# A four-layer convolution network on one core: the loads of norms and the stores of the result of layer 1 go from SyncE's DMA queue to POOL's

## The chip, the cores and the metric

The kernel runs on one core of one Trainium2 chip. The metric is the device time of one execution in microseconds (us). The kernel before takes 2373.32 us, the median of three runs (2372.58 to 2376.8).

The engines go by short names: PE is TensorE, DVE VectorE, ACT ScalarE, POOL GpSimd and SP SyncE. SP computes nothing here; its queue waits on semaphores and issues DMAs, in the order of the program.

## The reference

Four layers, each with a residual around it: `x = x + layer(group_norm(x))`, on x of 8 images x 32 channels x 128 x 128, fp32. The change touches layer 1 and the passage to layer 2:

```python
# layer 1
xu = _unfold(x)                                  # the 9 taps of a 3x3 window: b c h w 9
n = jnp.sqrt(jnp.sum(xu * xu, axis=1))           # norm over the channels, per tap
op = jnp.tanh(n @ op_w.T + op_b).reshape(b, h, w, 9, 9)
x_op = jnp.einsum('bchwj,bhwjk->bchwk', xu, op)  # a 9x9 operator for each pixel
out = jnp.einsum('bchwk,ock->bohw', x_op + xu, wr) + bias
# layer 2 begins with the group norm of x + out
```

## The kernel before, in words

**Order of the layers.** All engines are programmed by hand: each runs its own list of instructions in program order and waits on semaphores. Layer 0 (a convolution) is followed by a stage of nine steps (`for h in range(B + 1)`) that finishes layer 0, normalises its result and writes two tensors to DRAM: `xcl`, the pixels, and `nimg`, the norms over the channels. In each step ACT and DVE normalise (L954, L1386), POOL copies the two edge columns (L1164, L1165), ACT squares (L980), DVE sums over channels (L1394), ACT takes roots (L989 to L991), and SP stores the results (L477, L498).

**Layer 1 in blocks.** The rows of all images form one list, cut into 22 blocks (`BLOCKS`) of 48 rows, the last of half the width (`columns_of(21)` is 2 in place of 4). For a block m:
- *fill*, 14 steps (`fill_op`, L723): PE multiplies `norms` with the matrix of the operator, ACT takes the tanh (L1034), DVE adds the unit operator (`add_delta`, L1416). The fill of block m + 1 runs between the pieces of block m (`FILL_AFTER`).
- *main*, 16 pieces i (`main_op`, L748): PE multiplies the pixels in `xs` with the operator; ACT (L1042) or DVE (L1438) brings the products from PSUM to SBUF. `xs` has two buffers e. Pieces 0 to 3 read e = 0, pieces 4 to 7 e = 1, and 8 to 11 and 12 to 15 the same two again for the other half of the row, so each buffer is loaded twice in a block. In the last block pieces 4 to 7 and 12 to 15 are left out.
- *mix*, two halves (`mix_op`, L764): one right after piece 8, the other right after piece 0 of the next block. DVE adds the bias (`mixed_out`, L1429) into `stag`, one buffer for both halves, which is stored to `l1_dram`. `mixed_out(m, 0)` first waits for the stores of block m - 1 (`l1_stored`).

**SP's queue in layer 1.** One list for everything: in step m of its loop, `norms_in(m + 2)` (8 loads, L446, after the fill of block m has ended), `layer1_out(m - 1)` (4 stores, L462, after `mixed_out(m - 1, 1)`), then four groups of `pixels_in` (8 loads each, L455), each after the four pieces that free its buffer: after piece 3 for piece 8, after 7 for 12, after 11 for piece 0 of the next block, after 15 for its piece 4. The norms of blocks 0 and 1 are loaded much earlier, in step h = 4 of the stage before. In step m = 20 SP also issues the first loads of layer 2: `x1_in(0)` and `l1_in(0)`, then `x1_in(1)` and `x1_in(2)`, once the norms and operators they overwrite are done with. After the loop come `layer1_out(21)` and `l1_in(1)` (L360).

**POOL.** After the edge copies of the eight steps (the last for h = 7) POOL has nothing to do in layer 1. Its next work is `tail_sum(0)` (L1179): for each quarter of an image it adds layer 1's result to x, as soon as `x1_in(0)` and `l1_in(0)` have landed. DVE's statistics of layer 2 (`tail_stats(0)`, L1203) take these quarters; they stand on DVE after the last `mixed_out`.

Of the kernel before, what the change touches and what calls it, by code (L numbers as in the profile page):

```python
# [11 lines left out]
B, C, H, W = 8, 32, 128, 128  # L12
# [18 lines left out]
PR, PC = 3, 4  # L31
PIX = PR * PC
LANES = (PR + 2) * (PC + 2)
PHASES = PC + 2
NU = W // PC
# [3 lines left out]
NROW = PHASES * NU  # L39
STEPS = TAPS * PIX  # L40
NV = 4
BLOCKS = -(-B * HP // (PR * 4 * NV))
FILL = 8
FILLS = -(-STEPS // FILL)
# [31 lines left out]
def columns_of(m):  # L76

    return min(NV, (B * HP // PR - 4 * NV * m) // 4)


def first_row(m, q):

    return PR * (4 * NV * m + columns_of(m) * q)
# [56 lines left out]
def four_layers(nc, x, conv0_w, conv0_b, bn_gamma, bn_beta, filt_x, filt_y, conv1_w, mix1_w, conv1_b, op_rows,  # L140
# [35 lines left out]
    with ExitStack() as ctx:  # L176
# [174 lines left out]
        def own_quads(m, f):  # L351

            return op_quads(m)[:, 2 * f:2 * f + -(-fill_steps(f) // 2), :, :]

        @block.sync
        def _(sp):
            def rows_in(tile, src, loaded):
# [78 lines left out]
            rows_in(yt[1], image(y_dram, 1), yt_loaded[1])  # L436
            rows_in(xt[1], image(x, 1), xt_loaded[1])

            def norms_in(m):

                n = columns_of(m)
                for g in range(4):
                    for t in range(2):
                        rows = bass.AP(tensor=nimg, offset=first_row(m, 2 * t + g % 2) * NROW, ap=[[NU, LANES], [PR * NROW, n], [1, NU]])
                        dst = norms[C * g:C * g + LANES, m % 2, t, 0:n * NU].rearrange("p (n u) -> p n u", u=NU)
                        sp.dma_start(dst, rows).then_inc(norms_loaded[m % 2], 16)  # L446

            def pixels_in(m, half, e):

                for q in range(4):  # L450
                    for j in range(2):
# [1 line left out]
                                      ap=[[NU * C, LANES], [C, HALF_U], [1, C]])  # L453
                        dst = xs[C * q:C * q + LANES, e, j, :, C * (q % 2):C * (q % 2) + C]
                        sp.dma_start(dst, src).then_inc(xs_loaded[e], 16)  # L455

            def layer1_out(m):

                n = columns_of(m)
                for q in range(4):  # L460
                    dst = bass.AP(tensor=l1_dram, offset=first_row(m, q) * C * W, ap=[[W, C], [C * W, PR * n], [1, W]])
                    sp.dma_start(dst, stag[C * q:C * q + C, 0:n, :, :].rearrange("p n a w -> p (n a) w")).then_inc(l1_stored, 16)  # L462

            for h in range(B + 1):
                if h + 2 < B:
# [19 lines left out]
                        place_tap(j)  # L485
                if h == 4:
                    sp.wait_ge(norm_stored[0], 16)
                    norms_in(0)
                    norms_in(1)
                    for sub in range(2):  # L490
                        pixels_in(0, 0, sub)
                if h == B - 1:
# [16 lines left out]
                rows_in(ld_first if t == 0 else ld[t == 1], layer1_image(t), ld_loaded[t % 2])  # L509

            for m in range(BLOCKS):
                if m + 2 < BLOCKS:
                    sp.wait_ge(fill_mm, FILLS * (m + 1))
                    norms_in(m + 2)
                if m:
                    sp.wait_ge(mix_out, 2 * m)
                    layer1_out(m - 1)
                for half in range(2):
                    for sub in range(2):
                        if m + half < BLOCKS and (sub == 0 or columns_of(m + half) == NV):  # L520
                            sp.wait_ge(main_mm, mains(m, 8 * half + 4 * sub + 4))
                            pixels_in(m + half, 1 - half, sub)
                if m == BLOCKS - 2:
                    sp.wait_ge(main_mm, MAINS * (BLOCKS - 1))
                    sp.wait_ge(l1_stored, 64 * (BLOCKS // 2))
                    x1_in(0)
                    l1_in(0)
                    sp.wait_ge(fill_mm, FILLS * BLOCKS)
                    x1_in(1)
                    x1_in(2)  # L530
            sp.wait_ge(mix_out, 2 * BLOCKS)
            layer1_out(BLOCKS - 1)
            l1_in(1)
            sp.wait_ge(l1_stored, 64 * BLOCKS)

# [609 lines left out]
        def _(pool):  # L1145
# [15 lines left out]
            for h in range(B):  # L1161
# [4 lines left out]
                if h == B - 2:  # L1166
                    pool.wait_ge(x1_stored[0], 16 * (B // 2))
                    nc.gpsimd.memset(w_op, 0.0).then_inc(op_zero, 1)

            def quarter(tile, q):  # L1170
                return tile[:, QC * q:QC * q + QC, :]

# [468 lines left out]
```

## Time and profile before

| | us |
|---|---|
| median of the runs | 2373.32 (2372.58 to 2376.8) |
| the profiled execution | 2379.39 |
| its span, first to last instruction | 2377.6 |
| PE busy | 1984.7 (83%) |
| DVE busy | 1207.3 (51%) |
| ACT busy | 1137.8 (48%) |
| POOL busy | 185.8 (8%) |

The profiled execution is 6.07 us (0.26%) longer than the median; 1.8 us of its time lie outside the span. Instructions that only issue a DMA are not counted as busy. In the chain of work that ended last, SP's issues stand as SPq. In the timeline, successive instructions of one line and engine are merged, so a piece there can hold waits. A start is counted from the first instruction of the span, and the figure in brackets is the idle time of the engine just before, with what ended it.

### The profile page before, as it was taken

The numbers are of one execution on the slowest core, as the hardware profiler recorded it, in microseconds if no ns is written. First come the engines' busy times: TensorE is split into PE (matmuls) and PEld (weight loads), VectorE is DVE, ScalarE is ACT, GpSimd is POOL, SyncE is SP. The second block draws the span as 40 slices with busy tenths as digits, with TensorE's granted clock in tenths as the row PEclk, the third lists the DMA queues.
The fourth block names the chain that finished last, engine by engine and source line by source line (L and its number), as shares of the span: only waits on it lengthen the run. The fifth ranks groups of instructions, "written<-read, shape, count | busy, mean of one in ns | idle before, by whom it ended". The sixth has DMA issues, their size and how long they took to land.

```text
span 2377.6 us, 85390 instructions
## 1 busy us (share of the span) xinstructions
PE 1984.7 (83%) x38916; PEld 1407.6 (59%) x38916; DVE 1207.3 (51%) x2300; ACT 1137.8 (48%) x1986; POOL 185.8 (8%) x131
## 2 busy tenths in 40 slices
PE   3787599999997899989898999995468888886966
PEld 2454344444444777777777777773365655655766
DVE  3455234444445555555555555552376666542535
ACT  0111335666664655555565555552466667741210
POOL 1000000000001000000000000001323333120000
PEclk9888799999998999999999999997768989985755
DMA  6766735669545334444443444446335653296798
GB/s 134 190 155 137 142 72 142 161 161 214 165 126 175 62 63 81 70 70 82 70 81 64 83 68 81 68 79 186 78 120 153 170 161 112 73 198 196 163 290 254
DMA packets 610284, 306.13 MB, mean 129 GB/s; under 512 B 418236, under 2 KB 586054, under 8 KB 602566
## 3 DMA queue, kind: packets, MB, share of 16 engines
q1 hardware_dynamic: 599376, 283.93, 51.8%
q10 hardware_dynamic: 10560, 16.93, 2.9%
q8 instruction: 295, 4.83, 0.9%
q14 instruction: 53, 0.43, 0.1%
HBM read 172.28 MB, written 128.54 MB: 127 GB/s over the span
## 4 chain that ended last, share of the span: by engine, by line
PE 65%; SPq 9%; DVE 7%; ACT 7%; DMA 6%; issue 5%; ACTq 0%; POOL 0%; DVEq 0%
PE ps L644 12%; PE ps L685 12%; PE ps L764 11%; PE ps L692 7%; PE ps L723 7%; PE ps L748 6%; SPq L455 5%; DMA arena<-xcl 4%; ACT arena L954 3%; PE ps L803 3%; SPq L360 2%; ACT arena L1042 2%; DVE arena L1494 1%; PE ps L825 1%; PE ps L885 1%
## 5 line engine op out<-in xcount | busy, mean ns | idle before, releaser
L1416 DVE TENSOR_TENSOR arena<-arena 128x1024 f32<-128x1024 f32 (+1 forms) x308 | 350.6, 1160 | 236.3 <-ACT arena L1034 235.6
L748 PE MATMUL ps<-arena 62*64 62x108 f32 x11008 | 339.8, 257 | 89.3 <-DMA arena<-xcl 56.5
L748 PEld LDWEIGHTS ps<-arena 62*64 62x64 f32 x11008 | 292.4, 134 | 129.9 <-issue 33.8
L1034 ACT ACTIVATE arena<-ps 128x1024 f32<-128x1024 f32 (+1 forms) x308 | 297.4, 982 | 144.5 <-PE ps L723 144.1
L1042 ACT COPY arena<-ps 128x864 f32<-128x864 f32 x258 | 222.3, 880 | 265.3 <-PE ps L764 240.2
L723 PE MATMUL ps<-arena 63*64 63x128 f32 (+1 forms) x9504 | 325.8, 270 | 25.8 <-ACT arena L1034 13.4
L954 ACT ACTIVATE arena<-arena,nmr,rstd 128x128 f32<-128x128 f32 x752 | 295.2, 512 | 31.9 <-DVE nmr L1230 31.9
L685 PE MATMUL ps<-arena 128*128 128x512 f32 x640 | 289.2, 598 | 15.3 <-ACT arena L968 15.3
L723 PEld LDWEIGHTS ps<-arena 63*64 63x64 f32 x9504 | 280.3, 135 | 32.6 <-issue 17.0
L764 PE MATMUL ps<-arena 64*64 64x384 f32 (+1 forms) x3168 | 262.7, 478 | 1.5 <-issue 1.5
L685 PEld LDWEIGHTS ps<-arena 128*128 128x128 f32 x640 | 120.8, 190 | 168.7 <-issue 168.7
L644 PE MATMUL ps<-arena 32*32 32x512 f32 x4608 | 177.2, 672 | 37.1 <-issue 29.1
L764 PEld LDWEIGHTS ps<-arena 64*64 64x64 f32 x3168 | 145.9, 134 | 92.9 <-issue 30.0
L644 PE MATMUL ps<-arena,w_conv 32*32 32x512 f32 x4608 | 179.4, 651 | 12.2 <-DVE arena L1529 6.7
L692 PE MATMUL ps<-arena 128*128 128x512 f32 x384 | 176.3, 594 | 0.0
L644 PEld LDWEIGHTS ps<-arena 32*32 32x32 f32 x4608 | 107.2, 109 | 100.5 <-issue 67.9
L1203 DVE BATCH_NORM_STATS2 st<-arena 128x6 f32<-128x128 f32 x768 | 156.2, 276 | 2.2
L1179 POOL TENSOR_TENSOR arena<-arena 128x1024 f32<-128x1024 f32 x32 | 83.4, 2636 | 929.3 <-DMA arena<-l_dram 928.8
L1429 DVE TENSOR_SCALAR arena<-ps,bias 128x192 f32<-128x192 f32 x172 | 60.0, 411 | 187.7 <-PE ps L764 187.7
L1374 DVE TENSOR_TENSOR arena<-arena 128x512 f32<-128x512 f32 x64 | 47.3, 740 | 160.5 <-ACT arena L973 159.8
L644 PEld LDWEIGHTS ps<-arena,w_conv 32*32 32x32 f32 x4608 | 79.2, 108 | 83.5 <-issue 54.4
L692 PEld LDWEIGHTS ps<-arena 128*128 128x128 f32 x384 | 72.0, 189 | 89.2 <-issue 87.7
(135 smaller groups left out, 1825.7 us busy)
## 6 DMA issues: line engine op xcount, KB each, us to landing
arena<-xcl SPq DMA_DIRECT2D x688, 60.0 KB, 2.7
x_dram<-arena SPq DMA_DIRECT2D x16, 2048.0 KB, 7.3
arena<-x_dram SPq DMA_DIRECT2D x16, 2048.0 KB, 15.5
arena<-l_dram SPq DMA_DIRECT2D x32, 1024.0 KB, 13.7
xcl<-arena SPq DMA_DIRECT2D x8, 3072.0 KB, 10.9
arena<-in_x SPq DMA_DIRECT2D x32, 512.0 KB, 10.0
y_dram<-arena ACTq DMA_DIRECT2D x64, 256.0 KB
arena<-in_x SPq DMA_DIRECT2D x16, 1024.0 KB, 16.1
```

Of the source, the lines that this page charges most:

```text
L455: sp.dma_start(dst, src).then_inc(xs_loaded[e], 16)
L644: m = pe.matmul(ps[C * j:C * j + C, bank + g, :], weights[C * g:C * g + C, dy, dx, :], tile[C * g:C * g + C, r:r + CR, dx:dx + W], start=t ...
L685: m = pe.matmul(ps[:, n % 2, :], circ[:, d, :], yp[h % 2][:, 4 * n:4 * n + 4, 4 - d:4 - d + W], start=d == 0, stop=d == 4)
L692: m = pe.matmul(ps[:, 2 + n % 2, :], circ[:, 5 + d, :], yp[h % 2][:, 4 * n:4 * n + 4, 4 - d:4 - d + W], start=d == 0, stop=d == 2)
L723: mm = pe.matmul(ps[T2 * t:T2 * t + T2, fill_bank(f) + e, i:sub * n:sub], w_op[T2 * e:T2 * e + C + LANES + 1, FILL * f + sub * e + i, :], ...
L748: mm = pe.matmul(ps[T2 * j:T2 * j + T2, bank + t, STEPS * uu:STEPS * uu + STEPS], xs[T2 * t:T2 * t + C + LANES, e, j, u, :], own[T2 * t:T2 ...
L764: mm = pe.matmul(ps[T2 * t:T2 * t + T2, MIX_BANK + j, 0:n // 2 * HALF_U * PIX], w_mix[T2 * j:T2 * j + T2, kk, :], ysb[T2 * j:T2 * j + T2, ...
L954: m = nc.scalar.activation(tile[:, c], src[:, c], ACT.Identity, scale=rstd[:, gn.slot + n % 2, c:c + 1], bias=nmr[:, gn.slot + n % 2, c:c ...
L1034: nc.scalar.activation(own, raw_op, ACT.Tanh).then_inc(fill_tanh, 1)
L1042: nc.scalar.copy(ysb[:, :, e, u:u + UG, :].rearrange("p t u s -> p t (u s)"), ps[:, bank:bank + 2, 0:UG * STEPS]).then_inc(main_out_a, 1)
L1203: m = nc.vector.bn_stats(st[:, c, :], tile[:, c, :])
L1416: nc.vector.tensor_tensor(own, own, d, ALU.add).then_inc(op_done, 1)
```

## The change

POOL issues the norm loads and the stores of layer 1; SP keeps the pixel loads and the first loads of layer 2. `norms_in` takes the engine as an argument. POOL's new list stands behind its edge copies and ahead of `tail_sum`: the norms of blocks 0 and 1, then for each block the norms of m + 2 and the stores of m - 1, at last the stores of block 21. On SP, `l1_in(1)` now waits for the stores of the first 21 blocks, not for `mixed_out(21, 1)`. The number, shape and destination of all DMAs stay as they were.

```diff
+        def norms_in(eng, m):
...
+                    eng.dma_start(dst, rows).then_inc(norms_loaded[m % 2], 16)
...
                 if h == 4:
                     sp.wait_ge(norm_stored[0], 16)
-                    norms_in(0)
-                    norms_in(1)
                     for sub in range(2):
                         pixels_in(0, 0, sub)
...
             for m in range(BLOCKS):
-                if m + 2 < BLOCKS:
-                    sp.wait_ge(fill_mm, FILLS * (m + 1))
-                    norms_in(m + 2)
-                if m:
-                    sp.wait_ge(mix_out, 2 * m)
-                    layer1_out(m - 1)
                 for half in range(2):
...
-            sp.wait_ge(mix_out, 2 * BLOCKS)
-            layer1_out(BLOCKS - 1)
+            sp.wait_ge(l1_stored, 64 * (BLOCKS - 1))
             l1_in(1)
             sp.wait_ge(l1_stored, 64 * BLOCKS)
...
+            pool.wait_ge(delta_ready, 1)
+            pool.wait_ge(norm_stored[0], 16)
+            norms_in(pool, 0)
+            norms_in(pool, 1)
+            for m in range(BLOCKS):
+                if m + 2 < BLOCKS:
+                    pool.wait_ge(fill_mm, FILLS * (m + 1))
+                    norms_in(pool, m + 2)
+                if m:
+                    pool.wait_ge(mix_out, 2 * m)
+                    layer1_out(m - 1)
+            pool.wait_ge(mix_out, 2 * BLOCKS)
+            layer1_out(BLOCKS - 1)
+
             def quarter(tile, q):
                 return tile[:, QC * q:QC * q + QC, :]
```

## Rows read from the trace of the kernel before

**Rows 1.** The page: the chain that ended last, share of the span by line.
```profile
PE ps L644 12%; PE ps L685 12%; PE ps L764 11%; PE ps L692 7%; PE ps L723 7%; PE ps L748 6%; SPq L455 5%; DMA arena<-xcl 4%; ACT arena L954 3%; PE ps L803 3%; SPq L360 2%; ACT arena L1042 2%; DVE arena L1494 1%; PE ps L825 1%; PE ps L885 1%
```
**Rows 2.** The waits of SP's queue: what waited for what, us, times, longest.
```profile
SPq L455 <- PE ps L748: 245.8, 78, 9.7
```
**Rows 3.** The waits of all engines: PE on the pixel loads.
```profile
PE ps L748 <- DMA arena<-xcl: 56.5, 29, 23.1
```
**Rows 4.** Timeline of PE: waits ahead of piece 0 (first, last of 20).
```profile
812.49 0.97 PE L748 MATMUL ps<-arena 62*64 62x108 f32 x32 [1.08 <-DMA arena<-xcl]
...
1628.79 1.72 PE L748 MATMUL ps<-arena 62*64 62x108 f32 x32 [1.33 <-DMA arena<-xcl]
```
**Rows 5.** Timeline of PE: waits ahead of piece 8 (first, last of 8).
```profile
793.41 0.97 PE L748 MATMUL ps<-arena 62*64 62x108 f32 x32 [0.36 <-DMA arena<-xcl]
...
1529.52 0.97 PE L748 MATMUL ps<-arena 62*64 62x108 f32 x32 [0.50 <-DMA arena<-xcl]
```
**Rows 6.** Timeline of PE, last block: the wait for its second pixels.
```profile
1663.00 1.72 PE L748 MATMUL ps<-arena 62*64 62x108 f32 x32 [23.14 <-DMA arena<-xcl]
```
**Rows 7.** Timeline of SP's queue: one block, then the last.
```profile
1104.45 3.67 SPq L446 DMA_DIRECT2D arena<-nimg  x8
1109.66 2.64 SPq L462 DMA_DIRECT2D l_dram<-arena  x4
...
1638.54 15.69 SPq L462 DMA_DIRECT2D l_dram<-arena  x4
1654.28 6.56 SPq L455 DMA_DIRECT2D arena<-xcl  x8
```
**Rows 8.** Lines L446, L462, L455: duration of an issue, ns min/median/max.
```profile
L446 SPq DMA_DIRECT2D arena<-nimg x176: 337/414/5077, 563.2 to 1557.3; - x176
L462 SPq DMA_DIRECT2D l_dram<-arena x88: 307/472/14304, 821.6 to 1677.7; - x88
L455 SPq DMA_DIRECT2D arena<-xcl x688: 315/471/2342, 575.5 to 1660.4; - x172
```
**Rows 9.** Groups of instructions: POOL's copy of the other edge column, mean ns.
```profile
L1165 POOL COPY arena<-arena 128x992 f32<-128x992 f32 x8 | 11.3, 1415 | 0.0
```
**Rows 10.** DMA issues: KB each, median us from issue to landing.
```profile
arena<-nimg SPq DMA_DIRECT2D x168, 15.0 KB, 1.7
```
**Rows 11.** Timeline of POOL, from the stage before layer 1 to layer 2.
```profile
751.93 1.01 POOL L1165 COPY arena<-arena 128x992 f32<-128x992 f32 x1
1647.79 9.22 POOL L1179 TENSOR_TENSOR arena<-arena 128x1024 f32<-128x1024 f32 x4 [894.85 <-DMA arena<-l_dram]
```
**Rows 12.** Timeline of all engines, the start of layer 1.
```profile
743.62 3.69 PE L723 MATMUL ps<-arena 63*64 63x128 f32 x64 [0.28 <-DVE sd L1223]
...
757.32 1.28 ACT L1034 ACT_TABLE_LOAD   x1
```
**Rows 13.** Waits of ACT: an instruction without a tile, a table load, behind a wait.
```profile
ACT L939 <- PE ps L644: 48.2, 1, 48.2
```
**Rows 14.** The chain that ended last, the passage to layer 2.
```profile
1639.93 14.30 SPq L462
...
1675.61 0.74 DVE arena L1429 x2
1676.35 6.20 DVE st L1203 x32
```
**Rows 15.** Timeline of DVE in blocks 8 and 9: both halves of the result.
```profile
1108.24 1.39 DVE L1429 TENSOR_SCALAR arena<-ps,bias 128x192 f32<-128x192 f32 x4 [3.52 <-PE ps L764]
...
1129.49 1.39 DVE L1429 TENSOR_SCALAR arena<-ps,bias 128x192 f32<-128x192 f32 x4 [3.51 <-PE ps L764]
```
**Rows 16.** Timeline of PE: the last fill step and the wait ahead of piece 0.
```profile
1097.11 0.62 PE L723 MATMUL ps<-arena 63*64 63x128 f32 x16
...
1100.52 0.97 PE L748 MATMUL ps<-arena 62*64 62x108 f32 x32 [1.26 <-DMA arena<-xcl]
```
**Rows 17.** Groups: DVE's addition of the unit operator, mean ns.
```profile
L1416 DVE TENSOR_TENSOR arena<-arena 128x1024 f32<-128x1024 f32 (+1 forms) x308 | 350.6, 1160 | 236.3 <-ACT arena L1034 235.6
```

More of the change, by code:

```diff
@@ L353, in own_quads @@
             return op_quads(m)[:, 2 * f:2 * f + -(-fill_steps(f) // 2), :, :]
+        def norms_in(eng, m):
+            n = columns_of(m)
+            for g in range(4):
+                for t in range(2):
+                    rows = bass.AP(tensor=nimg, offset=first_row(m, 2 * t + g % 2) * NROW, ap=[[NU, LANES], [PR * NROW, n], [1, NU]])
+                    dst = norms[C * g:C * g + LANES, m % 2, t, 0:n * NU].rearrange("p (n u) -> p n u", u=NU)
+                    eng.dma_start(dst, rows).then_inc(norms_loaded[m % 2], 16)
         @block.sync
@@ L437, in _ @@
             rows_in(xt[1], image(x, 1), xt_loaded[1])
[L439 to L446, printed above, removed]
             def pixels_in(m, half, e):
@@ L455, in pixels_in @@
                         sp.dma_start(dst, src).then_inc(xs_loaded[e], 16)
[L457 to L462, printed above, removed]
             for h in range(B + 1):
@@ L1168, in _, with layer1_out @@
                     nc.gpsimd.memset(w_op, 0.0).then_inc(op_zero, 1)
+            def layer1_out(m):
+                n = columns_of(m)
+                for q in range(4):
+                    dst = bass.AP(tensor=l1_dram, offset=first_row(m, q) * C * W, ap=[[W, C], [C * W, PR * n], [1, W]])
+                    pool.dma_start(dst, stag[C * q:C * q + C, 0:n, :, :].rearrange("p n a w -> p (n a) w")).then_inc(l1_stored, 16)
+            pool.wait_ge(delta_ready, 1)
[11 more added lines that the diff above has]
+            layer1_out(BLOCKS - 1)
             def quarter(tile, q):
```

## The prediction

> **What bounds the kernel now.** I read four views. The chain that ended last [rows 1] gives SP's pixel issues 5% of the span and their landing 4%. That looks like a queue that sets the pace, but it doesn't say that the queue is *late*. The waits of SP's queue do: 78 of the groups of pixel loads, of 22 x 4 less the few that the last blocks lack, found SP idle and waiting for PE to free the buffer [rows 2]. So the norms and stores ahead of them had been issued by then. A queue that waits for its consumer gains nothing from less work.
>
> The waits of the engines give the most that the relief can bring: PE stood 56.5 us for pixels, 29 times, the longest 23.1 [rows 3]. The timeline splits them. Twenty come ahead of piece 0 of a block [rows 4], 28.6 us together. Their group is issued after piece 11, and between it and the stores lie two groups of pixels; no norm or store precedes it closely. Eight come ahead of piece 8 [rows 5], 4.7 us together; their group does stand behind norms and stores. One is the last block's [rows 6], 23.14 us. A block takes (1628.79 - 812.49) / 20 = 40.8 us [rows 4].
>
> **The change part by part.**
>
> *What SP is rid of.* In one block 8 norm loads (3.67 us) and 4 stores (2.64 us) [rows 7]. The stores end at 1109.66 + 2.64 = 1112.30, and the next pixel group begins at about 1112.7, when piece 3 is done: just in time. Where norms ran longer, piece 8 paid. Of its 4.7 us I give back half, -2.4, since the stores still share the DMA engines with these pixels (bounds 0 and -4.7).
>
> *The last block.* The fourth store of block 20 could not be issued for 14.30 us, the longest issue of its line [rows 8], because 8 MB of layer 2's loads (by their shapes in the code, three of 2 MB and two of 1 MB) had been issued just ahead; the pixels stand behind it and are issued from 1654.28 to 1660.84 [rows 7], and PE goes on at 1663.00. Without the stores the pixels reach that same full queue themselves, at about 1639.9, and the 8 MB still lie ahead of them. I take the first two as accepted early, so the last leave 1.5 us sooner: -1.5. Bounds: 0, and the whole 14.3.
>
> *Price of an issue on POOL.* The trace has none. SP's takes 0.41 us (norms) and 0.47 us (stores) by the median; the longest of a pixel load is 2.34 us [rows 8]. These are the bounds. POOL's own work of the smallest kind near it, an edge copy, takes 1.4 us in the mean [rows 9], in the middle between them: I take c = 1.4 us, for norms and stores alike. The landing I take as SP's, 1.7 us [rows 10]. A block then costs POOL 12 x 1.4 = 16.8 us of 40.8; it has no other work there.
>
> The Trainium skill, "DMA: Bandwidth & Descriptors", section "Specifications", puts the first byte of a DMA issued from GpSimd at about 1 us and of one from SyncE at about 0.6 us. By that difference alone on top of SP's issue times, the sum would be about +7 us and not the +18 below; no run here shows it yet.
>
> *The start of layer 1.* The norms of block 0 used to lie in SBUF long before. Now they are behind POOL's last edge copy, which ends at 751.93 + 1.01 = 752.94 [rows 11]. Eight issues take 8c = 11.2, the landing 1.7: 765.8. Before, PE did the first two fill steps from 743.62 in 3.69 us (one is 1.85), and ACT began its tanh with a table load at 757.32 [rows 12]. That load follows a wait: the one of L939 stood 48.2 us for PE [rows 13]. So ACT begins at 765.8 + 1.85 = 767.7 and not 757.3: +10.4, or 8c - 0.8 in general. The fill of block 0 is a ring of PE, ACT and DVE behind it and moves whole. ACT's squares and roots, until 757.3, still hide the first of POOL's work; without that cover the delay would be counted from 752.94 and be 14.7. The norms of block 1 follow, 11.2 us more; they cost nothing, since the fill of block 1 begins after the whole fill of block 0, and up to 11.2 if it did not.
>
> *The end of layer 1.* POOL's additions `tail_sum(0)` ran at 1647.79 for 9.22 us [rows 11], inside PE's last wait, and were done long before DVE wanted them. Now they stand behind the stores of block 21, which wait for the last `mixed_out`, at 1675.61 + 0.74 = 1676.35. DVE took the statistics right there, 6.20 us [rows 14]. Now come four stores 4c = 5.6, the additions 9.2, and the last quarter of the statistics 1.55: 16.4 in place of 6.2, +10.2 (4c + 4.6 in general). From there a chain of short steps leads on, with nothing in it that waits for data, so nothing absorbs this. `l1_in(1)` is issued earlier, but `tail_sum(1)` was not late before: 0. `l1_in(2)` follows the additions and comes some 10 us later, with more than that to spare.
>
> *Steady state.* A store must land before the next half of the result needs `stag`: 1108.24 + 1.39 to 1129.49, so 19.9 us [rows 15], and four stores with landing take about 8. The norms for m + 2 have over half a block. Both cost 0 until an issue takes over 4 us; then DVE's `mixed_out`, and behind it the mix and fill steps that share its PSUM bank, would wait. One collision is new: POOL may start the norms when the last fill step ends, at 1097.7, while the pixels of piece 0 are still landing until 1100.52 [rows 16]. That is two of 15 KB beside eight of 60 KB (30 lanes x 16 columns x 128 B), 30/480 of some 3 us, 0.2 us a block at most; I take 0.05, so +1.0 for 21 blocks (0 to +4).
>
> **Sum.** +10.4 + 10.2 - 1.5 - 2.4 + 1.0 = +17.7 us, 2379.39 to 2397.1 for the profiled execution. That one is 6.07 us above the median of the runs; on the median it makes 2373.32 + 17.7 = 2391.0 us. With c at its bounds, 12c + 3.7 for the start and end gives +8.9 to +31.8, less 2.9: 2379 to 2402. The measurement can tell about 0.2%, 4.7 us, from no change.
>
> **The rivals.**
>
> *Cheap issues, no measurable change (0.13).* POOL issues at SP's price, 0.47: 12 x 0.47 + 3.7 = 9.3 at the two ends. If all of piece 8's waits go and the last block gains 1.5, with the collision +1.0: 9.3 - 4.7 - 1.5 + 1.0 = +4.1, 2377.4 us. For it: 15 KB is little to describe. Against: POOL takes over 1 us even for a plain copy.
>
> *Faster, by the last block (0.09).* If the pixels of block 21 are accepted at 1640 and pass the 8 MB, the 14.3 us go, and with piece 8's 4.7 there is 19.0 to set against 12c + 3.7. It breaks even at c = 1.27 and shows as faster below 0.88; at c = 0.47 it gives 9.3 - 19.0 = -9.7, 2363.6 us. For it: the blocked instruction is a store that leaves SP. Against: the loads that block it stay on SP, ahead of the pixels.
>
> *Slower still, POOL in DVE's way (0.20).* DVE's addition of the unit operator reads two tiles of SBUF, 1.16 us each, 14 a block [rows 17]. If POOL, while it makes up a DMA, holds what DVE needs for its second tile, 16.8 of 40.8 us are taken, and 6 of 14 additions wait 0.7 us on average. ACT already keeps each waiting 0.77 us (236.3 / 308), so most is absorbed; with one a block on the path it costs 21 x 0.7 = 15 us, 2406 us. The same end is reached if an issue takes 2.5 us or more. The Trainium skill, "SBUF — State Buffer", section "SBUF: two separate sides", says that VectorE and GpSimd share a pair of ports, and that a VectorE instruction of two-port mode keeps GpSimd from writing its descriptors, while one with two SBUF inputs conflicts only with a GpSimd operation that reads SBUF. By that rule the additions here would pass; no run here shows it yet.
>
> **How the numbers follow.** The forecast has the rest, 0.58. It and the slower rival lie above +0.2%: 0.78. Same is 0.13 and faster 0.09. The forecast's own range is 2379 to 2402; the range runs from 2375, which takes in most of the cheap case, to 2408, past the slower rival's middle.
>
> **What would show it.** Right: the first tanh at about 768, and `tail_sum(0)` after the last `mixed_out` with DVE's statistics waiting for it; POOL's issues near 1.4 us; the block still about 40.8 us with PE's waits ahead of piece 0 unchanged; the pixels of the last block blocked in place of the store. Wrong: a last wait of PE well under 20 us, a block shorter than 40 us, or issues of 0.5 us on POOL. A block of 42 us or more, with DVE's L1416 longer than 1.16 us, would speak for the slower rival.

## The result and the profile after

The kernel after takes 2406.86 us (median of 4 runs, 2403.98 to 2416.23), the kernel before 2375.06 us beside it (median of 4, 2372.58 to 2381.54). The difference of the medians is 31.8 us, where +17.7 us was forecast; the ratio is 1.0122, 95% interval 1.0096 to 1.0149, so **slower by 23 to 35 us**, 29 in the middle. The direction held, and so did the wide range (2375 to 2408); the forecast's own range from the bounds of c (2379 to 2402) and its size did not.

The profiled execution is the longest of the four, 2416.23 us, 36.8 us above the profiled one of before (2379.39 us). Sums over the two traces are made against these 36.8 us. What the timed rounds say (repeated executions of both kernels, from which the ratios come) is told apart from them.

From the page of the kernel after: the span; busy time by engine; the queue that POOL feeds; DVE's addition of the unit operator among the groups. The last two rows are from the list of its DMA issues.

```profile
span 2414.4 us, 85391 instructions
...
PE 1994.7 (83%) x38916; PEld 1413.4 (59%) x38916; DVE 1211.5 (50%) x2300; ACT 1137.7 (47%) x1986; POOL 342.5 (14%) x395
...
q0 software_dynamic: 11200, 19.57, 3.9%
...
L1421 DVE TENSOR_TENSOR arena<-arena 128x1024 f32<-128x1024 f32 (+1 forms) x308 | 349.9, 1160 | 254.5 <-ACT arena L1018 254.1
...
arena<-nimg POOLq DMA_DIRECT2D x168, 15.0 KB, 3.0
l_dram<-arena POOLq DMA_DIRECT2D x84, 192.0 KB, 3.8
```

The change does what it says: norms (L362) and stores are POOL's now, on a queue of its own. **An issue costs POOL about 0.6 us, not 1.4** (the rows by line follow). The additions of DVE, L1421, last 1160 ns as in [rows 17]: the issues of POOL do not hold them up. The landing of the norms rose from 1.7 us [rows 10] to 3.0. The same 19.57 MB also go in other pieces: SP's queue (q1) has 57712 packets less than before (599376 to 541664), POOL's has 11200.

The issues themselves, by line: duration in ns, least, median and longest.

```profile
L362 POOL DMA_DIRECT2D arena<-nimg x176: 575/584/819, 747.6 to 1564.1; - x176
...
L1159 POOL DMA_DIRECT2D l_dram<-arena x88: 567/617/645, 823.4 to 1698.1; - x88
```

Set beside [rows 8], POOL is dearer by the median (0.58 for 0.41 us, 0.62 for 0.47) but steady: none of its issues in this trace was held up, where SP's longest were 5 and 14 us.

The waits of SP's queue, the row that answers to [rows 2]:

```profile
SPq L455 <- PE ps L732: 432.8, 82, 13.6
```

SP now waits 433 us for PE where it waited 246. The relief came as more idle time on a queue that was not late.

### Where the time went, by stretches

The columns are worked out from starts in the timelines: from the last pair of edge copies to piece 0 of block 0; from there to the last block's wait for pixels; that wait; from its end to the end of the last `mixed_out`; from there to the end of the span. One profiled execution each, in us. The kernels below the second line are the experiments.

| kernel | copies to piece 0 | blocks | last wait | wait to `mixed_out` | to the end | span |
|---|---|---|---|---|---|---|
| before | 26.2 | 862.7 | 23.1 | 13.4 | 701.3 | 2377.6 |
| after | 32.8 | 875.7 | 22.8 | 19.1 | 718.2 | 2414.4 |
| before, again | 26.0 | 872.0 | 24.1 | 13.3 | 704.8 | 2385.1 |
| norms early | 25.7 | 882.0 | 22.1 | 19.3 | 716.6 | 2412.0 |
| sum first | 33.1 | 871.7 | 23.1 | 18.9 | 703.3 | 2399.1 |
| sum of image 1 held | 33.1 | 872.9 | 23.9 | 18.2 | 711.6 | 2403.0 |
| norms later in a block | 32.8 | 871.7 | 22.2 | 19.5 | 717.7 | 2406.8 |
| both ends mended | 25.8 | 879.7 | 24.2 | 19.6 | 704.4 | 2394.6 |
| stores alone | 25.7 | 873.1 | 24.2 | 19.5 | 701.1 | 2383.8 |
| norms alone | 25.7 | 872.1 | 23.0 | 13.6 | 700.5 | 2381.2 |
| all three mended | 25.7 | 872.2 | 23.5 | 13.3 | 707.3 | 2379.6 |
| image load held | 33.8 | 870.8 | 22.3 | 13.8 | 712.3 | 2395.8 |
| before, x later | 25.8 | 864.3 | 12.1 | 14.5 | 705.2 | 2368.7 |
| mended, x later | 25.8 | 868.0 | 12.4 | 14.2 | 705.4 | 2368.2 |

After against before: +6.6 at the start, +13.0 in the blocks, -0.3 in the last wait, +5.7 behind it, +16.9 to the end, and -5.2 ahead of the copies, where the programs are the same (that start moves by 13 us over all these traces). That is the 36.8 us. The blocks and the stretch to the end also differ by 9 and 4 us between two traces of the kernel *before*, so differences of that size need timed rounds.

**The start.** Timeline of the kernel after, POOL, SP's queue, ACT and PE, up to piece 0:

```profile
746.68 1.02 POOL L1149 COPY arena<-arena 128x992 f32<-128x992 f32 x1
747.64 9.48 POOL L362 DMA_DIRECT2D arena<-nimg  x16
747.77 0.32 SPq L470 DMA_DIRECT2D xcl<-arena  x1
...
752.07 1.28 ACT L1018 ACT_TABLE_LOAD   x1
759.76 4.22 PE L707 MATMUL ps<-arena 63*64 63x128 f32 x96 [21.67 <-DMA arena<-nimg]
...
761.80 1.02 ACT L1018 ACTIVATE arena<-ps 128x1024 f32<-128x1024 f32 x1 [8.44 <-PE ps L707]
...
778.56 0.97 PE L732 MATMUL ps<-arena 62*64 62x108 f32 x32 [2.44 <-DVE arena L1421]
```

From the end of the last copy, 747.70, to PE's first fill step 12.1 us pass; 12.9 were forecast. But two errors meet in that sum. Eight issues take 8 x 0.58 = 4.7 us and not 11.2. And the first norms do not land in 1.7 us; the chain that ended last shows their landing:

```profile
751.93 7.69 DMA arena<-nimg
```

7.7 us. SP had issued a 3 MB store (L470) just beside these loads; that the store held them is likely, but no run here moved it. ACT loaded its table at 752.07, *while* it waited, and was not behind the wait as the forecast had it. Its first tanh comes 14.1 us after the copies, where before it came at 757.32 + 1.28 = 758.60, 5.7 after 752.94 [rows 11, 12]: +8.4. The ring of block 0 then runs with three fill steps in hand and gives 1.8 back: +6.6.

**The last block.** Timeline of PE, and of SP's queue, in the kernel after:

```profile
1654.33 20.56 SPq L455 DMA_DIRECT2D arena<-xcl  x8
1674.93 34.19 SPq L369 DMA_DIRECT2D arena<-l_dram  x4
1677.09 1.72 PE L732 MATMUL ps<-arena 62*64 62x108 f32 x32 [22.83 <-DMA arena<-xcl]
...
1683.81 1.37 PE L732 MATMUL ps<-arena 62*64 62x108 f32 x44 [0.32 <-ACT arena L1026]
...
1687.61 1.34 PE L732 MATMUL ps<-arena 62*64 62x108 f32 x20 [2.43 <-issue]
...
1690.15 5.21 PE L748 MATMUL ps<-arena 64*64 64x192 f32 x72 [1.20 <-issue]
```

With no store ahead of them, the pixels reach the full queue themselves: one of their eight issues takes 12.15 us in the chain of this stretch, and PE waits 22.83 us where it waited 23.14 [rows 6]. What follows is new. The group of 64 matmuls at 1683.81 is broken in two, with 2.43 us between in which PE waits for no semaphore that the profile shows, and the mix step takes 5.21 us. Before, those groups were:

```profile
1669.41 1.75 PE L748 MATMUL ps<-arena 62*64 62x108 f32 x64 [0.32 <-ACT arena L1042]
...
1672.39 3.16 PE L764 MATMUL ps<-arena 64*64 64x192 f32 x72 [1.23 <-issue]
```

Busy time by stretch, of the kernel after. The columns are us, then PE, PEld, DVE, ACT and POOL with their instructions, the granted clock, the DMA share and GB/s:

```profile
1682.50:1685.20 2.70, 2.36 (x84) 1.90 (x77) 0.74 (x2) 2.02 (x3) 0.00 (x0) 1.00 1.07 218
1685.20:1687.60 2.40, 0.00 (x0) 0.00 (x0) 0.00 (x0) 1.81 (x2) 0.00 (x0) 0.99 0.06 10
1687.60:1690.10 2.50, 1.34 (x20) 1.01 (x19) 1.06 (x1) 0.00 (x0) 0.00 (x0) 0.50 0.00 0
1690.10:1695.40 5.30, 5.21 (x72) 4.29 (x72) 0.00 (x0) 0.00 (x0) 0.00 (x0) 0.60 0.01 3
```

And of the kernel before, the step that answers to the last of these:

```profile
1672.40:1675.60 3.20, 3.15 (x72) 2.80 (x72) 0.00 (x0) 0.23 (x1) 0.00 (x0) 1.00 0.02 5
```

The DMA engines are full until 1685.2, with `l1_in(1)`, which is issued at 1674.93 and no longer waits for the last `mixed_out`. PE stops at 1685.18. After this gap, 2.4 us without a matmul, the granted clock stands at 0.50, the lower of the two levels (1.2 GHz), and the mix step runs at 0.60 in the mean where it ran at 1.00. The term of 5.7 us is the gap (2.4), the broken group (1.37 + 1.34 - 1.75 = 1.0), the mix step (5.21 - 3.16 = 2.05), and 0.3 ahead of them.

**The end.** Timeline of the kernel after, from the last `mixed_out` on:

```profile
1695.43 0.74 DVE L1434 TENSOR_SCALAR arena<-ps,bias 128x192 f32<-128x192 f32 x2 [5.38 <-PE ps L748]
1696.46 2.25 POOL L1159 DMA_DIRECT2D l_dram<-arena  x4 [40.80 <-DVE arena L1434]
1698.73 18.43 POOL L1184 TENSOR_TENSOR arena<-arena 128x1024 f32<-128x1024 f32 x8
1707.99 1.65 DVE L1208 BATCH_NORM_STATS2 st<-arena 128x6 f32<-128x128 f32 x8 [0.65 <-POOL arena L1184]
...
1711.08 6.24 DVE L1217 TENSOR_TENSOR dev<-st,mu 128x32 f32<-128x32 f32 x2
```

And of the kernel before:

```profile
1683.98 0.33 DVE L1212 TENSOR_TENSOR dev<-st,mu 128x32 f32<-128x32 f32 x2
...
1690.96 18.70 POOL L1179 TENSOR_TENSOR arena<-arena 128x1024 f32<-128x1024 f32 x8 [33.94 <-DMA arena<-l_dram]
```

As forecast, DVE's statistics wait for `tail_sum(0)`, which stands behind the last stores: they end 13.5 us after `mixed_out` and not 6.2 [rows 14], +7.3 where +10.2 was forecast with the dearer issue. What was not forecast is the last row. POOL's eight additions are `tail_sum(0)` *and* `tail_sum(1)` in one run until 1717.16, and two subtractions of small SBUF tiles on DVE, 0.33 us together before, take until 1717.32: +5.9 us.

### The profile page after: what moved, and what is told of

Its sections match the earlier page's. It is cut to its first block, busy times and chain, and to the rows that moved or that the text cites. A ratio compares the mean times of both kernels' runs of the same rounds, so it can differ in the third digit from the quotient of the medians.

```text
span 2414.4 us, 85391 instructions
## 1 busy us (share of the span) xinstructions
PE 1994.7 (83%) x38916; PEld 1413.4 (59%) x38916; DVE 1211.5 (50%) x2300; ACT 1137.7 (47%) x1986; POOL 342.5 (14%) x395
## 3 DMA queue, kind: packets, MB, share of 16 engines
q1 hardware_dynamic: 541664, 264.36, 48.1%
q0 software_dynamic: 11200, 19.57, 3.9%
q8 instruction: 295, 4.83, 0.9%
## 4 chain that ended last, share of the span: by engine, by line
PE 61%; SPq 9%; DVE 7%; ACT 7%; issue 7%; DMA 7%; POOL 1%; ACTq 0%; DVEq 0%; POOLq 0%
PE ps L628 12%; PE ps L748 11%; PE ps L669 11%; PE ps L676 6%; PE ps L707 6%; PE ps L732 6%; SPq L455 6%; ACT arena L938 4%; DMA arena<-xcl 4%; PE ps L787 3%; SPq L369 2%; DVE arena L1499 2%; ACT arena L1026 2%; DVE arena L1421 1%; PE ps L869 1%
## 5 line engine op out<-in xcount | busy, mean ns | idle before, releaser
L1421 DVE TENSOR_TENSOR arena<-arena 128x1024 f32<-128x1024 f32 (+1 forms) x308 | 349.9, 1160 | 254.5 <-ACT arena L1018 254.1
L669 PE MATMUL ps<-arena 128*128 128x512 f32 x640 | 288.9, 597 | 14.1 <-ACT arena L952 14.1
L748 PE MATMUL ps<-arena 64*64 64x384 f32 (+1 forms) x3168 | 268.4, 487 | 1.2 <-issue 1.2
L748 PEld LDWEIGHTS ps<-arena 64*64 64x64 f32 x3168 | 153.0, 138 | 92.3 <-issue 33.7
L362 POOL DMA_DIRECT2D arena<-nimg x176 | 102.4, 590 | 522.0 <-PE ps L707 520.3
L628 PEld LDWEIGHTS ps<-arena 32*32 32x32 f32 x4608 | 99.4, 107 | 104.8 <-issue 72.3
```

The source lines that it names most:

```text
L628: m = pe.matmul(ps[C * j:C * j + C, bank + g, :], weights[C * g:C * g + C, dy, dx, :], tile[C * g:C * g + C, r:r + CR, dx:dx + W], start=t ...
L669: m = pe.matmul(ps[:, n % 2, :], circ[:, d, :], yp[h % 2][:, 4 * n:4 * n + 4, 4 - d:4 - d + W], start=d == 0, stop=d == 4)
L748: mm = pe.matmul(ps[T2 * t:T2 * t + T2, MIX_BANK + j, 0:n // 2 * HALF_U * PIX], w_mix[T2 * j:T2 * j + T2, kk, :], ysb[T2 * j:T2 * j + T2, ...
L1421: nc.vector.tensor_tensor(own, own, d, ALU.add).then_inc(op_done, 1)
```

## The experiments

The theory after this reading: four delays that add up, at the start (the norms behind the copies), at the end (the sums behind the stores), at the subtraction (POOL's additions in DVE's way) and in the last block (`l1_in(1)` too early); and something in the blocks, of unknown size. The rivals put the time into collisions of transfers inside the blocks, or into POOL's queue as such. Ratios are to the kernel before on the same chip.

### Norms early

The first two norm groups go to POOL's list at step 3 of the stage before, as early as they were on SP.

```diff
@@ POOL, for h in range(B + 1)
+                if h == 3:
+                    pool.wait_ge(delta_ready, 1)
+                    pool.wait_ge(norm_stored[0], 16)
+                    norms_in(pool, 0)
+                    norms_in(pool, 1)
...
-            pool.wait_ge(delta_ready, 1)
-            pool.wait_ge(norm_stored[0], 16)
-            norms_in(pool, 0)
-            norms_in(pool, 1)
```

> The changed kernel, with the norms of blocks 0 and 1 issued by POOL after its edge copies of step h = 3, long before layer 1. My theory: the changed kernel's first fill waited for these loads (PE stood 21.7 us for them), and from the last edge copy to piece 0 of block 0 it took 32.8 us in place of 26.2 us; all of these 6.7 us go, so about 2400 us where the changed kernel takes 2406.9, ratio to the kernel before about 1.010. Rival A (the loss sits in the software queue of POOL all through the blocks, not at the ends): within 2 us of the changed kernel, 1.013. Whichever: 26.2 us from edge copy to piece 0 shows the term itself.

1.0088 [1.0065, 1.0112]. The stretch from the copies to piece 0 is 25.7 us again (table): the start's term, 6.6 us in the trace of after, is gone by this edit alone. The rounds alone (1.0122 to 1.0088, with intervals that overlap) would not settle it.

### Sum first

`tail_sum(0)` ahead of the last stores on POOL.

```diff
-            pool.wait_ge(mix_out, 2 * BLOCKS)
-            layer1_out(BLOCKS - 1)
...
             tail_sum(0)
+            pool.wait_ge(mix_out, 2 * BLOCKS)
+            layer1_out(BLOCKS - 1)
             tail_sum(1)
```

> The changed kernel, with POOL's additions for image 0 of layer 2 ahead of the last four stores. My theory: DVE's statistics of image 0 then follow the last bias addition at once (6.2 us and not 13.5 us to their end), 7.3 us less; the stall of DVE's two-input subtraction (6.24 us in place of 0.32 us), which I put down to POOL's additions for image 1 running at that moment, goes only in part, since these additions begin some 2.5 us after the last bias addition: 4 us of it stay. Together about -9 us, 2398 us, ratio 1.009. Rival B (the stall has nothing to do with POOL's additions): -7 us at most, and the subtraction's time unchanged. Rival A: no gain over 2 us.

1.0078 [1.0058, 1.0099]. Timeline of POOL and DVE in this kernel:

```profile
1695.67 6.28 DVE L1207 BATCH_NORM_STATS2 st<-arena 128x6 f32<-128x128 f32 x32
...
1698.36 9.24 POOL L1181 TENSOR_TENSOR arena<-arena 128x1024 f32<-128x1024 f32 x4
...
1703.39 4.38 DVE L1216 TENSOR_TENSOR dev<-st,mu 128x32 f32<-128x32 f32 x2
```

The statistics stand right behind `mixed_out` again. The two subtractions are still long, now beside the four additions at 1698.36 that end at 1707.60; they end at 1707.77. The stretch to the end is 15 us shorter than after's; these two steps account for 7.2 + 1.9 = 9.1 of it; the rest is not accounted for.

### Sum of image 1 held

`tail_sum(1)` waits until DVE is through with its three small steps.

```diff
             tail_sum(0)
+            pool.wait_ge(gn2.dev, 1)
             tail_sum(1)
```

> The changed kernel, with one wait more: POOL begins the additions for image 1 only when DVE has finished the deviations of image 0. My theory: the 6.24 us subtraction falls back to 0.3 us, and 4 to 6 us go, about 2402 us; additions for image 1 begin some 10 us later and are still in time for DVE. Rival B (the subtraction waits for something else): it stays at 6 us and the time does not move.

1.0095 [1.0067, 1.0123]. Timeline of DVE and POOL in this kernel:

```profile
1706.34 0.33 DVE L1218 TENSOR_TENSOR dev<-st,mu 128x32 f32<-128x32 f32 x2
...
1707.38 18.50 POOL L1184 TENSOR_TENSOR arena<-arena 128x1024 f32<-128x1024 f32 x8 [4.15 <-DVE dev L1223]
```

With no addition of POOL beside them the subtractions take 0.33 us. So **these operations of DVE, with two inputs in SBUF, are held while POOL adds**: 6.24 us beside the end of a run of eight additions, 4.38 beside the end of a run of four, 0.33 beside none. The issues of DMAs on POOL, on the other hand, left DVE's two-input additions at 1160 ns. The Trainium skill, "SBUF — State Buffer", section "SBUF: two separate sides", states that a VectorE instruction with two SBUF inputs conflicts only with a GpSimd operation that reads SBUF; the rows agree on both counts.

How long one is held is another matter. In the two kernels above it lasted until POOL's run was over, through two or three of POOL's additions (2.3 us each). In "image load held" further down, the two subtractions take 2.39 and 2.38 us and the next step of DVE 2.29, each as long as one addition, while POOL's run goes on. And the trace of the kernel before already had such a case, which the prediction did not use: of 32 two-input additions of layer 2 (L1471), 1.31 us by the median, the longest takes 3.38 beside POOL's L1179. By line, "image load held", then the kernel before:

```profile
L1218 DVE TENSOR_TENSOR dev<-st,mu x48: 196/208/2389, 345.1 to 2114.1; 128x32 f32<-128x32 f32 x48
...
L1471 DVE TENSOR_TENSOR arena<-arena x32: 1211/1306/3382, 1725.1 to 2089.6; 128x1024 f32<-128x1024 f32 x32
```

### Norms later in a block

The norms of m + 2 wait for piece 0 of block m, so that they do not land beside its pixels.

```diff
                     pool.wait_ge(fill_mm, FILLS * (m + 1))
+                    after(pool, main_mm, mains(m, 1) if m else 0)
                     norms_in(pool, m + 2)
```

> The changed kernel, with the norms of block m + 2 issued only after piece 0 of block m (about where SyncE's queue had them before), so no longer beside the pixels that piece 0 waits for. My theory: this collision is what made a block longer (41.45 us in place of 40.8 us in the two traces), by longer waits ahead of piece 0 (35.9 us in sum in place of 28.6 us) and the low clock that follows the longest: 5 to 10 us go, about 2399 us. Rival C (the longer blocks are the clock of that one execution or the stores in POOL's queue): no change over 2 us, waits ahead of piece 0 still about 35 us.

1.0111 [1.0083, 1.014], against 1.0122 for after: no gain that can be told, though the two intervals do not exclude one of 5 to 10 us either. The waits ahead of piece 0 came to 33.7 us, with 35.9 in the trace of after; the 28.6 us of the first trace of before, to which they were to return, were not typical of that kernel either, since its second trace has 34.5. Nothing here says that the collision of the norms with the pixels of piece 0 is what the blocks pay for.

### The kernel before, again

No edit: the same program, for its spread.

> The kernel before once more, for its spread and a second trace. Ratio 1.000 within 0.003. What it is to tell: in the first trace the forty half-blocks between the mix steps of the first 21 blocks took 816.5 us, in the five traces with POOL's queue 825 to 835 us. If the longer blocks come from POOL's queue, this second trace stays within 5 us of 816; if they are the spread of single executions, it lands at 822 or more.

1.001 [0.9989, 1.0032]. The forty half-blocks took 826.9 us, so the second answer holds: 816 against 825 to 835 was the spread of single executions. Its blocks are 872.0 us in the table where the first trace of the same program has 862.7. A single trace therefore can't price the blocks to better than some 10 us.

### Both ends mended

The three edits above that helped, together: norms early, sum first, sum of image 1 held.

```diff
+                if h == 3:
...
+                    norms_in(pool, 1)
...
             tail_sum(0)
+            pool.wait_ge(mix_out, 2 * BLOCKS)
+            layer1_out(BLOCKS - 1)
+            pool.wait_ge(gn2.dev, 1)
             tail_sum(1)
```

> The changed kernel with both ends mended: norms of blocks 0 and 1 issued in step h = 3, the additions for image 0 ahead of the last stores, those for image 1 behind DVE's deviations. My theory: 26 us from edge copy to piece 0 and some 701 us from the last bias addition to the end, as in the kernel before; what is left is the longer blocks, 9 to 15 us, ratio 1.004 to 1.006, about 2390 us where the kernel before takes 2380. Rival A (a cost of POOL's queue that shows wherever it is used, also in layer 2): over 710 us behind the last bias addition and a ratio over 1.009.

1.0063 [1.0039, 1.0087]. Against 1.0122 that is 0.0059 x 2375 = 14 us back, and both ends have the lengths of before (25.8 and 704.4 us in the table). Some 15 us (0.0063 x 2381) remain, and they lie neither at the start nor at the end; the last block still takes 19.6 us behind its wait.

### Stores alone, norms alone

The two halves of the change. In the first, SP issues the norms as before and POOL the stores, with the end mended. In the second, POOL issues the norms, the first two groups early, and SP the stores and `l1_in(1)` as before.

```diff
@@ stores alone, against after: on SP
             for m in range(BLOCKS):
+                if m + 2 < BLOCKS:
+                    sp.wait_ge(fill_mm, FILLS * (m + 1))
+                    norms_in(m + 2)
...
@@ norms alone, against after: on SP
+                if m:
+                    sp.wait_ge(mix_out, 2 * m)
+                    layer1_out(m - 1)
...
-            sp.wait_ge(l1_stored, 64 * (BLOCKS - 1))
+            sp.wait_ge(mix_out, 2 * BLOCKS)
+            layer1_out(BLOCKS - 1)
             l1_in(1)
```

> Stores alone on POOL's queue (additions for image 0 ahead of the last four, additions for image 1 behind the deviations), norms left on SyncE's queue. Theory S (the longer blocks come from the stores, which now run beside the pixel loads that follow piece 3 and are no longer queued ahead of them): forty half-blocks at 825 us or more, ratio 1.004 or more. Theory N (they come from the norms): 816 to 820 us, ratio within 0.003 of 1.

> Norms alone on POOL's queue, those of blocks 0 and 1 in step h = 3, stores left on SyncE's queue and the end as in the kernel before. Theory N: forty half-blocks at 825 us or more, ratio 1.004 or more, with longer waits ahead of piece 0. Theory S: 816 to 820 us, ratio within 0.003 of 1.

Stores alone: 1.0043 [1.0024, 1.0062]. Norms alone: 1.0036 [1.0017, 1.0054]. The two theories were to exclude each other, and both conditions were met: forty half-blocks of 828.7 us with the stores moved and 825.3 with the norms moved, neither of them told from the 826.9 of the kernel before. So neither half is singled out. The table tells them apart in the last block: 19.5 us from the wait to `mixed_out` with the stores on POOL and `l1_in(1)` early, 13.6 with `l1_in(1)` where it was. Timeline of PE in "stores alone", the gap in the same broken group as in the kernel after:

```profile
1674.01 0.77 PE L737 MATMUL ps<-arena 62*64 62x108 f32 x20 [2.21 <-issue]
```

### Image load held, alone and with both ends mended

`l1_in(1)` waits for the last `mixed_out`, as it did before the change: once in the kernel after and nothing else, once on top of "both ends mended".

```diff
             sp.wait_ge(l1_stored, 64 * (BLOCKS - 1))
+            sp.wait_ge(mix_out, 2 * BLOCKS)
             l1_in(1)
```

> The changed kernel with only l1_in(1) put back behind the last bias addition. My theory: 13.4 us from PE's last wait to the last bias addition in place of 19.1 us; the additions for image 1 then begin later, since their load does, and DVE's two-input subtraction meets POOL's additions no more (0.3 us in place of 6.2 us), so 8 to 11 us go together, about 2397 us, ratio 1.008. Rival D: gaps and time stay. Rival B (the subtraction waits for something other than those additions): it stays at 6 us.

> The kernel with both ends mended, and l1_in(1) put back behind the last bias addition, where it stood before. My theory: in all kernels with the earlier l1_in(1) the last block took 18 to 20 us from PE's last wait for pixels to the last bias addition, with two idle gaps of PE that no engine released, while this 1 MB x 2 load ran; in those without it 13.3 to 13.6 us. So back to some 13.4 us, 5.8 us less than with the ends mended alone: about 2389 us where the kernel before takes 2381, ratio 1.004. Rival D (POOL's queue in the last block, the four stores, causes the gaps): they stay, 1.006.

Alone: 1.0109 [1.0084, 1.0135]. All three mended: 1.0053 [1.0032, 1.0074]. In both, the last block is whole again: 13.8 and 13.3 us from the wait to `mixed_out`. Timeline of PE, POOL and DVE in the first:

```profile
1676.54 1.75 PE L733 MATMUL ps<-arena 62*64 62x108 f32 x64 [0.32 <-ACT arena L1027]
...
1679.53 3.16 PE L749 MATMUL ps<-arena 64*64 64x192 f32 x72 [1.23 <-issue]
...
1696.08 9.23 POOL L1185 TENSOR_TENSOR arena<-arena 128x1024 f32<-128x1024 f32 x4 [0.82 <-DMA arena<-l_dram]
...
1698.38 4.69 DVE L1218 TENSOR_TENSOR dev<-st,mu 128x32 f32<-128x32 f32 x2
```

So **the place of one load, and nothing else, sets the 5.7 us**. What in PE it holds, the traces suggest. A queue of kind "instruction" (q8) brings packets of 16 KB all through the kernel (295 of them, 4.83 MB). In the kernel before, one of them begins in the 3 us after the wait; so it does in "norms alone" and in "image load held". In the kernel after none begins between the end of the wait, 1677.1, and 1684.8, while the load's transfers fill the DMA engines; it comes in the 2.8 us after that, for 2.4 of which PE stands. DMA queues of the kernel before in 1663:1666, and of the kernel after in 1684.8:1687.6:

```profile
q8 instruction: 1, 0.02, 2.9%
...
q8 instruction: 1, 0.02, 3.0%
```

So PE probably stood for instructions that came late behind the load. That is read from the order of events; the rows do not say whose instructions a packet holds, and no edit parted this from another cause. The rounds alone do not resolve these 5.7 us (1.0122 to 1.0109, 1.0063 to 1.0053, inside the intervals); the trace does.

Two expectations of the first run missed: a ratio of 1.008, and the subtractions were to go back to 0.33 us, and took 4.69. `tail_sum(1)` now waits for its data, but the data of its first half arrive at 1696, still ahead of DVE's small steps. The sums of image 1 are late enough in the kernel before because `tail_sum(0)` is done there long before [rows 11] and its statistics are too.

With start and last block as before and the end close to it (707.3 us, where the traces of before have 701.3 and 704.8), 0.53% remains: 0.0053 x 2378 = 12.6 us, interval 7.6 to 17.6.

### The x loads later

The trace of the last block says that 8 MB of layer 2's loads stand ahead of its pixels. In the kernel before, and in the fully mended one, two of them (2 MB each, of x) go behind the last stores.

```diff
@@ the kernel before
                     l1_in(0)
-                    sp.wait_ge(fill_mm, FILLS * BLOCKS)
-                    x1_in(1)
-                    x1_in(2)
             sp.wait_ge(mix_out, 2 * BLOCKS)
             layer1_out(BLOCKS - 1)
+            sp.wait_ge(fill_mm, FILLS * BLOCKS)
+            x1_in(1)
             l1_in(1)
+            x1_in(2)
```

> The kernel before, with the loads x1_in(1) and x1_in(2) (2 MB each) moved from ahead of the last block's second pixels to behind the last stores. My theory: these 4 MB, and not the blocked store, are what the pixels stand behind; PE's last wait falls from 23 us to 5 to 9 us, and 14 to 18 us go: about 2365 us, ratio 0.993. Rival E (the first 4 MB of layer 2 alone fill the queue until 1655): the wait stays over 15 us and the time within 5 us of the kernel before.

> POOL's queue with both ends and l1_in(1) mended, and x1_in(1) and x1_in(2) behind the last bias addition. My theory: as the moved loads in the kernel before, on top of the mended kernel: ratio 0.997, 2374 us; slower than the kernel before with the same move by the 0.3 to 0.5% that POOL's queue costs in the blocks. If it were faster than that one, POOL's queue would gain once the ends are mended.

On the kernel before: **0.9961 [0.9945, 0.9976], 2368.04 us**, faster than both kernels. On the mended one: 0.9977 [0.9958, 0.9996], 2372.14 us, not faster than the first. Timeline of SP's queue and PE in the first:

```profile
1639.18 7.74 SPq L455 DMA_DIRECT2D arena<-xcl  x8
...
1649.01 1.72 PE L748 MATMUL ps<-arena 62*64 62x108 f32 x32 [12.06 <-DMA arena<-xcl]
```

The wait fell from 23.1 to 12.1 us, not to 5 to 9 as expected, and 9 us were gained in place of 14 to 18. What is left probably stands behind the other 4 MB, `x1_in(0)` and `l1_in(0)`, which were left in place; no run moved those. That is where this stage had time to give, and it needed no second queue.

### What stays open: the blocks

The kernels with norms or stores on POOL's queue have blocks of 873.6 us in the mean of 11 traces (868.0 to 882.0), those without 866.3 of 3 (862.7, 864.3, 872.0). 7 us apart, with ranges that overlap; the rounds give 12.6 for "all three mended", and 0.0036 x 2381 = 8.6 for "norms alone", of which the table shows no other place. Busy times over the blocks, from the kernel before, its second trace, and the kernel after (one row of a view each, columns as above):

```profile
777.16:1639.80 862.64, 786.96 (x22976) 651.14 (x22976) 470.48 (x546) 486.79 (x549) 0.00 (x0) 0.99 0.43 76
```
```profile
770.95:1642.90 871.95, 788.34 (x22976) 652.74 (x22976) 470.73 (x546) 487.01 (x549) 0.00 (x0) 0.99 0.43 75
```
```profile
778.56:1654.30 875.74, 791.89 (x22976) 657.90 (x22976) 469.97 (x546) 486.85 (x549) 141.59 (x239) 0.99 0.46 75
```

DVE and ACT do their work in the same time. PE does not: the same 22976 matmuls take 787.0, 788.3 and 791.9 us. The clock, 0.99 in all three rows, hides a difference: the traces' record of it has 10.2, 13.7 and 23.9 us of these blocks at 0.50 (1.2 GHz). One such stretch of the kernel after, behind a wait of 3.22 us for the pixels of piece 0, and the same place of the kernel before, behind a wait of 2.40 us:

```profile
1148.30:1151.70 3.40, 3.40 (x60) 2.85 (x56) 0.00 (x0) 0.84 (x1) 0.00 (x0) 0.50 0.73 85
...
1143.50:1146.90 3.40, 3.40 (x60) 2.13 (x56) 1.23 (x1) 1.02 (x1) 0.00 (x0) 1.00 0.56 86
```

Over the 14 traces the time at 0.50 runs from 6.8 to 27.3 us, and the length of the blocks goes with it (correlation 0.92); the means are 10.2 us without POOL's queue and 18.3 with it. Most of these stretches stand behind a single halt of PE of 2 to 3.7 us, usually for the pixels of piece 0.

Added up along PE, the 7.3 us between the two means are 3.0 of longer busy time, 2.3 of waits for DVE, 1.5 of waits for pixels and 0.9 of idle time that nothing releases (-0.4 for the shortest gaps). Only the waits for DVE differ regularly: those ahead of pieces 1 to 8 are 3.2 to 3.8 us in all where the stores are SP's and 5.1 to 6.6 where they are POOL's, over 20 blocks. That is about 2 us. The others vary as much within one program: PE waits 28.6, 34.5 and 32.0 us ahead of piece 0 in the three traces without POOL's queue, 29.1 to 37.0 in the eleven with it. The rounds keep a part that none of this explains: "norms alone" has stores on SP, and a mean granted clock of 0.9055 over its executions beside 0.9058 for the kernel before, and is still 8.6 us slower. Its cause stays open.

## Why the prediction was right and wrong

**What bounds the kernel: right.** SP's queue was not late, and its relief brought nothing that can be told: the waits ahead of piece 0 were 35.9 us (28.6 and 34.5 in the two traces of before), those ahead of piece 8 4.1 us in place of 4.7, so -0.6 and not -2.4, SP idled more, and the last block's wait stayed at 22.8 us. The forecast's -1.5 there was -0.3: the pixels were blocked in place of the store, as it said, but the first two were not enough to gain by. It also read that the 8 MB are the cause; taking half of them away halved the wait.

**Start: right in kind, +6.6 for +10.4.** The step "I take c = 1.4 us" failed: 0.58 us, near the lower of its two bounds and near the 0.5 that it had named as a sign of being wrong. The copy of an edge, work on data, was a poor neighbour; SP's issue, the same work on another engine, was the nearer one. "The landing I take as SP's, 1.7" failed the other way, 7.7 us beside a 3 MB store, and "that load follows a wait" was wrong too, since the table was loaded during the wait. The Trainium skill, "DMA: Bandwidth & Descriptors", section "Specifications", puts the first byte from GpSimd some 0.4 us later than from SyncE; the later norms here landed 3.0 - 1.7 = 1.3 us later by the median, so the sign agrees and the size does not; that landing also holds whatever ran beside the loads.

**End: right in kind, one term missing.** The statistics behind the stores came as described, +7.3 (4 x 0.57 + 4.6 = 6.9 by the forecast's own formula with the issue as these four measured it). The step that failed is "`l1_in(1)` is issued earlier, but `tail_sum(1)` was not late before: 0". It looked only at who waits for the load and the sum. The sum, moved against DVE's small steps, held them 5.9 us; the load, moved into PE's last steps, cost 5.7. An earlier start was booked as harmless, and both of the terms it brought are slowdowns of *other* work beside it.

**The blocks: wrong.** "Both cost 0", +1.0 for the collision and -2.4 for piece 8 gave -1.4 together; the rounds leave +12.6 (7.6 to 17.6) when all else is put back. That such a rest is there is shown. Its place is not: the traces have +7 in the blocks in the mean, 3.0 of it a PE that was busy longer on the same work and 2.3 its waits for DVE, and what brings them about stays open.

Together, by the rounds: 14 us for both ends, 2.4 for the last block (0.0010 x 2378; 5.7 by the trace) and 12.6 for the rest make 29, as they must, since the last is what the first two leave of 0.0122 x 2375. The forecast had 20.6 for the start and the end, where the two terms that it described measured 6.6 + 7.3. That its +17.7 came as near as it did is luck in part: the dear issue paid for terms that it did not see. That the result lies inside the range is luck too: its top was set by the slower rival and not by any of these terms.

**The rivals.** Cheap issues: the price came nearly true (0.58 for 0.47), the result did not, since other terms took its place. Faster by the last block: the pixels did not pass the 8 MB. POOL in DVE's way: DVE's L1421 is 1160 ns as before, so not by its DMA issues; it is POOL's additions in layer 2 that hold DVE, which the trace of before could have told. Its time, 2406, is met by coincidence.

## What to carry to other kernels

Before moving DMAs off a queue, read what that queue waits for: SP stood idle for its consumer ahead of 78 pixel groups, and here the second queue brought no gain and new orderings that cost. Of each step that a move lets start *earlier*, ask not only who waits for it but what runs beside it at the new time: the bulk load beside PE's last steps and POOL's sum beside DVE's small ones cost 11.6 us here. And where a wait stands behind bulk loads, move the loads: 4 MB issued later gave 9.3 us (0.0039 x 2378), with no second queue. Last, take a second trace of the same program before pricing a stretch from one: here its blocks differed by 9 us.

## What was not expected of the hardware

- Two subtractions of SBUF tiles on DVE, 0.33 us alone, took 6.24 us: they ended 0.16 us after POOL's run of eight additions (1717.32 and 1717.16), and the first was held through three instructions of POOL. In another kernel each was held for just one (2.39 and 2.38 us).
- An issue of a DMA took POOL 0.58 us for 15 KB and 0.62 us for 192 KB, within 0.25 us of that all through the trace, where SP's issue was held up to 14 us behind 8 MB of its own loads.
- A load of 2 MB in flight beside PE went with gaps of 2.2 and 2.4 us in a list of matmuls that waited for no semaphore; a packet of the queue of kind "instruction" came some 5 us later than without the load, and the granted clock stood at 0.50 after the gap of 2.4.
- Halts of PE of 2 to 3.7 us were followed, in many cases and not in all, by a stretch at 0.50 of the clock. Over the 14 traces the sum of these stretches went with the length of the blocks (correlation 0.92).
